# Moving the tile loads, the tile transposes and the routing steps of a fused mixture-of-experts and GRU kernel

## The chip, the cores and the metric

The kernel runs on one core of one Trainium2 chip. The metric is device time in microseconds (us). Three runs of the kernel before took 1331.42, 1333.41 and 1333.59 us; the median is 1333.41.

## The reference

The input x has 8 sequences of 512 positions with 256 channels, float32. Two layers are applied, each added to its input.

```
# layer 0, each of the 4096 tokens (C=256, HS=512, E=8 experts of HE=256, K=2)
shared = (silu(x @ w1) * (x @ w3)) @ w2
s      = sigmoid(concat(x, cond) @ router_W)          # 8 scores
pick the 2 experts with the largest s + router_bias
gates  = s_sel / sum(s_sel)        # 1/K where the sum is not over 1e-9
routed = sum_e combine[e] * (gelu(x @ W1e[e]) @ W2e[e])
x      = x + (shared + routed) / 3
# layer 1, a GRU over the 512 positions, H starts from cond
Z  = sigmoid(x_t @ Wxz.T + bxz + H @ Whz.T + bhz)
R  = sigmoid(x_t @ Wxr.T + bxr + H @ Whr.T + bhr)
H~ = tanh(x_t @ Wxh.T + bxh + (R * H) @ Whh.T + bhh)
H  = Z * H + (1 - Z) * H~
y_t = H @ Whq.T + bhq ;   out = x + y
```

## The kernel before

The tokens are cut into 32 tiles of 128 (16 positions of each of the 8 sequences). Iteration n of the main loop does the 16 recurrent steps s of tile n, and, in the gaps of these steps, layer 0 for later tiles, two tiles at a time. Such a pair p of tiles (2p, 2p+1) spans 32 recurrent steps. `place_of` gives for each step (n, s) the pair p and a number r from 0 to 31, here called the step number. For odd n, s = 5 to 15 is r = 0 to 10; for even n, s = 0 to 15 is r = 11 to 26; the first five steps of the next odd n are r = 27 to 31. Tables name the step number at which each piece of work is written: `ADD2` (adding an expert's output to x, L730), `SILU1` (silu of the shared part, L693), `RESIDUAL1` (L758), `BIAS2` (L743), `LATE_XT2`, `LOGITS2`, `BASE1`, `TANH1`, `ROUTE_AHEAD1` and `ROUTE1`. There is no scheduler: each engine runs its own stream in the order written.

One recurrent step goes so. PE multiplies the state by the R weights into `r_bank` and by the Z weights into `zc_bank` (L1075), then does four matmuls of layer 0 (`up_ps`, L963). ACT takes the tanh of `r_bank` (t_r, L574) and of z (L576). DVE transposes t_r (t_rT, L839), forms R*H (rhT, L842) and transposes the z factor (factors, L845). PE multiplies rhT into `zc_bank` (L1075). DVE does a middle piece of work if the tables name one, then terms (L854). ACT takes t_h (L594), DVE transposes it (L859) and a scan writes the new state hist (L862). PE fills the time with expert or projection products (L936), DVE with an end piece (an addition, a bias, a tile transpose), and the next step starts when hist is there.

Layer 0 needs each tile with channels in the partitions. For tiles 0 to 3 PE transposes it. For tiles 4 to 31, `load_late` (L377 to L385) reads 16 small blocks of x from HBM into a buffer of two tiles, `x_blocks`, and the tile itself in token order into `x_all`: 17 DMAs on SP's queue with one semaphore. The blocks are so arranged that one 128x256 transpose on DVE (L768) makes the tile's transpose of them. It is done for tile 2p+2 at step number 7 and for tile 2p+3 at step number 15.

SP's queue does, in each iteration n: wait for the gate inputs of tile n+1, store them (L410), read their first half back (`gate_rows(0)`, L393, four DMAs), store an output tile (L416), and read the second half back (`gate_rows(1)`, L393) once ACT has seeded the last step of tile n. The load of tile n+6 comes ahead of `gate_rows(1)` for odd n and behind it for even n. Ahead of the loop SP loads weights, then tile 4, then waits for the gate inputs of tile 0, stores them and reads them back, and loads tile 5.

Routing of a pair is 24 small DVE operations, each of which waits for the one before (`link`). They are middle pieces: twelve at step numbers 20 to 31 of the pair ahead, and twelve at 0, 1, 2, 4, 5, 9, 11, 12, 14, 15, 16 and 17. The gates must be there for `ADD2` at step number 17.

Of the kernel before, what the change touches and what calls it, by code (L numbers as in the profile page):

```python
# [17 lines left out]
def moe_then_gru(nc, x, cond, router_w, router_b, w1, w3, w2, we1, we2,  # L18
# [3 lines left out]
    ALU = mybir.AluOpType  # L22
# [14 lines left out]
    NG = 4  # L37
# [12 lines left out]
    with ctx:  # L50
# [92 lines left out]
        by_token = nc.dram_tensor("gate_inputs_by_token", [P, NG, RW], F32, kind="Internal").ap()  # L143


        ld_x = [sem(f"ld_x{i}") for i in range(2)]
        ld_router = sem("ld_router")
        ld_h0 = sem("ld_h0")
        ld_gru = sem("ld_gru")
# [9 lines left out]
        tr_done = sem("tr_done")  # L159
        tr_act = sem("tr_act")  # L160
        tr_dve = sem("tr_dve")
        ld_late = [sem(f"ld_late{i}") for i in range(2)]
# [54 lines left out]


        EARLY = 4
        WEIGHTS = [(0, "x", 0), (2, "x", 1), (4, "x", 2), (1, "h", 0), (3, "h", 1), (5, "h", 2), (6, "q", 0)]  # L220

        WSCALE = {"x": [1.0, 1.0, 1.0], "h": [1.0, 1.0, 0.5], "q": [1.0]}
# [78 lines left out]
        BIAS2 = {3: (0, -2), 4: (1, -2), 5: (2, -2), 9: (0, -1), 10: (1, -1), 11: (2, -1)}  # L301
        FINISH2, RESIDUAL1 = (6, 12), (7, 13)
        X_HIGH2, X_LOW2 = 26, 27
        LATE_XT2 = {7: 0, 15: 1}
        LOGITS2 = {14: (0, 0), 15: (0, 1), 16: (1, 0), 17: (1, 1)}
        BASE1, TANH1 = 18, 19
        ROUTE_AHEAD1 = list(range(20, SPAN))
        ROUTE1 = [0, 1, 2, 4, 5, 9, 11, 12, 14, 15, 16, 17]
        LATE_LOADS = NG * 2 * KC + 1
        def place_xT(t):  # L310

            return t if t < EARLY else EARLY + t % 4
# [1 line left out]
        def pair_xT(p):  # L314

            at = place_xT(2 * p)
            return xT_all[:, at:at + 2, :, :].rearrange("p n k t -> p (n k t)")

        def turn(t, g):
            return 2 * (NGR * (t // 2) + g) + t % 2  # L320

# [24 lines left out]
        def _(sp):  # L346
# [24 lines left out]
            for gate in range(GATES):  # L371
                for dst, src in ((bias_rows, gate_bx[gate]), (bias_h, gate_bh[gate])):
                    sp.dma_start(dst[:, :, COLS[gate]], src.rearrange("(a j n) -> a j n", a=1, j=NG)
                                 .to_broadcast([P, NG, GW])).then_inc(ld_bias, 16)
            sp.dma_start(bias_q[:, :], bhq.rearrange("(a c) -> a c", a=1).to_broadcast([P, C])).then_inc(ld_bias, 16)

            def load_late(t):  # L377

                for j in range(NG):
                    for b in range(2):  # L380
                        for k in range(KC):
                            src = x[b::2, t * TS:(t + 1) * TS, k * P + Q * j:k * P + Q * (j + 1)].rearrange("i t c -> t i c")
                            sp.dma_start(x_blocks[Q * j + TS * b:Q * j + TS * (b + 1), t % 2, k, :]
                                         .rearrange("t (i c) -> t i c", i=NG), src).then_inc(ld_late[t % 2], 16)
                sp.dma_start(x_all[:, t, :], x[:, t * TS:(t + 1) * TS, :]).then_inc(ld_late[t % 2], 16)  # L385

            load_late(EARLY)

            def gate_rows(half, done):

# [7 lines left out]
            sp.wait_ge(xs_zeroed, 1)  # L398
            gate_rows(0, xs_first)
            gate_rows(1, xs_second)  # L400
            sp.wait_ge(shared_ready, NSH)
            sp.wait_ge(we1_split, NE)
            load_late(EARLY + 1)

            def body(n, scan, proj, outs):
                if proj:
                    t = n + 1
                    sp.wait_ge(xp_ready, GATES * (t + 1))
                    sp.wait_ge(xs_second, 16 * NG * t)
                    sp.dma_start(by_token, xproj[:, :, :]).then_inc(xp_stored, 16)  # L410
                    sp.wait_ge(xp_stored, 16 * (t + 1))
                    sp.wait_ge(seeded_zc, TS * n + HALF)
                    gate_rows(0, xs_first)
                if outs:
                    sp.wait_ge(y_ready, n)
                    sp.dma_start(out[:, (n - 1) * TS:n * TS, :], y_out[:, :]).then_inc(out_stored, 16)  # L416
                late = n + EARLY + 2
                if late % 2 == 1 and late < NT:
                    sp.wait_ge(late_xT_ready, n + 1)
                    load_late(late)  # L420
                if proj:
                    sp.wait_ge(seeded_zc, TS * (n + 1))
                    gate_rows(1, xs_second)
                if late % 2 == 0 and late < NT:
                    sp.wait_ge(late_xT_ready, n + 1)
                    load_late(late)

            iterations(body)
            sp.wait_ge(out_stored, 16 * NT)
# [179 lines left out]
        def _(dve):  # L609
# [42 lines left out]
            def find_best(tiles, first):  # L652

                return [lambda: link(dve.tensor_reduce(best[:, tiles], sel[:, tiles, :], AX.X, ALU.max)),
                        lambda: link(dve.tensor_tensor(hit[:, tiles, :], sel[:, tiles, :], over_experts(best[:, tiles]), ALU.is_equal)),
                        lambda: link(dve.tensor_tensor(hit[:, tiles, :], hit[:, tiles, :], over_tiles(rank[:, :], tiles), ALU.mult)),
                        lambda: link(dve.tensor_reduce(best[:, tiles], hit[:, tiles, :], AX.X, ALU.max)),
                        lambda: link(dve.tensor_tensor(first[:, tiles, :], hit[:, tiles, :], over_experts(best[:, tiles]), ALU.is_equal))]

            def route(tiles):  # L660

                def no_first():
                    link(dve.scalar_tensor_tensor(sel[:, tiles, :], mask[:, tiles, :], -1e30, sel[:, tiles, :], ALU.mult, ALU.add))
# [59 lines left out]
            def accumulate(t, g):  # L723

                dve.wait_ge(dn_done, turn(t, g) + 1)
                if g > 0:
                    dve.wait_ge(acc_done, turn(t, g - 1) + 1)
                if g == 1 and t % 2 == 0:
                    dve.wait_ge(gates_ready, max(t // 2, 1))
                dve.scalar_tensor_tensor(x_all[:, t, :], dn_ps[t % 2][:, 0:C],  # L730
# [31 lines left out]
                shared_silu(p, u)  # L762
                shared_hidden(p, u)

            def late_xT(t):

                dve.wait_ge(ld_late[t % 2], 16 * LATE_LOADS * ((t - EARLY) // 2 + 1))
                dve.transpose(xT_all[:, place_xT(t), :, :].rearrange("p k t -> p (k t)"),  # L768
                              x_blocks[:, t % 2, :, :].rearrange("p k t -> p (k t)")).then_inc(late_xT_ready, 1)

            split_x(0)
            split_w13()
# [35 lines left out]
                add_bias(0, q)  # L808
            for u in range(NSH):
                shared(1, u)  # L810
            late_xT(EARLY)
            add_bias(1, 0)
            add_bias(1, 1)

            def late_routing(p, r):

                if r == BASE1 and EARLY <= 2 * p + 2 < NT:
                    add_base(p, slice(2 * p + 2, 2 * p + 4))
                if r in ROUTE_AHEAD1:
                    first_tile, at = 2 * p + 2, ROUTE_AHEAD1.index(r)  # L820
                elif r in ROUTE1:
                    first_tile, at = 2 * p, len(ROUTE_AHEAD1) + ROUTE1.index(r)
                else:
                    return
                if EARLY <= first_tile < NT:
                    ops = route(slice(first_tile, first_tile + 2))
                    assert len(ops) == len(ROUTE_AHEAD1) + len(ROUTE1)
                    ops[at]()

            def body(n, scan, proj, outs):  # L830
                for s in range(TS):
# [42 lines left out]
                    if r in LATE_XT2 and EARLY < 2 * p + 2 + LATE_XT2[r] < NT:  # L874
                        late_xT(2 * p + 2 + LATE_XT2[r])
                    if 0 < p + 1 < NPAIR and r == X_LOW2:
                        split_x(p + 1)

# [4 lines left out]
        def _(pe):  # L883
# [137 lines left out]
            def tile_logits(t, k):  # L1021

                if k == 0:
                    pe.wait_ge(late_xT_ready, t - EARLY + 1)
# [155 lines left out]
```

## Time and profile before

| What | Value |
|---|---|
| median of three runs | 1333.41 us |
| the profiled execution's own time | 1333.59 us |
| its span | 1331.5 us |
| PE busy | 1298.0 us, 97% |
| DVE busy | 1032.4 us, 78% |
| ACT busy | 803.2 us, 60% |
| mean granted TensorE clock | 0.998 |

The span runs from the first instruction to the last. In rows of a timeline the columns are start in us, duration in us, engine, line, operation, output<-input, and in brackets the engine's idle time before it and what ended it. The queue of SP shows the time in which it issues a DMA, not the transfer. A row with xN merges N instructions.

### The profile page before, as it was taken

Reading aid. Unit: us, or ns where it says so; the run is one execution under the profiler, and the core shown is the slowest. Engines: PE = TensorE matmul, PEld = TensorE weight load, DVE = VectorE, ACT = ScalarE, POOL = GpSimd, SP = SyncE. Lnnn points to the kernel's source line nnn. Section 1 sums busy time; section 2 is a strip of 40 time slices with the busy share of each in tenths; the row PEclk is TensorE's granted clock in tenths of the full one; section 3 lists DMA queues with packets and bytes.
Section 4 is the critical chain, followed back from the end, with each engine's and each line's share of the span. In section 5 each row is a group of like instructions: output and inputs, shape, how many; then the busy total and the mean of one; then the engine's idle time right before and its main releaser. Section 6 shows DMA issues by size and latency. Waiting matters only on the chain.

```text
span 1331.5 us, 84576 instructions
## 1 busy us (share of the span) xinstructions
PE 1298.0 (97%) x35702; PEld 886.2 (67%) x35702; DVE 1032.4 (78%) x6137; ACT 803.2 (60%) x4400; POOL 7.4 (1%) x26
## 2 busy tenths in 40 slices
PE   8999999999999999999999999999999999999886
PEld 7676666667666666767666676766666666666433
DVE  4568888788888878888887888878787887877765
ACT  4156666666666666666666666666666665666554
POOL 1000000000000000000000000000000000000000
PEclk9999999999999999999999999999999999999999
DMA  8121111112121111202111021111101111010110
GB/s 263 24 53 18 51 23 34 36 30 50 18 51 23 34 37 22 57 18 51 23 33 37 18 59 20 40 33 33 39 18 51 28 36 32 21 41 10 43 20 11
DMA packets 79250, 51.35 MB, mean 39 GB/s; under 512 B 43032, under 2 KB 74264, under 8 KB 78872
## 3 DMA queue, kind: packets, MB, share of 16 engines
q1 hardware_dynamic: 78872, 45.95, 14.7%
q8 instruction: 282, 4.62, 1.4%
q14 instruction: 96, 0.79, 0.2%
HBM read 29.13 MB, written 16.78 MB: 34 GB/s over the span
## 4 chain that ended last, share of the span: by engine, by line
PE 92%; DVE 3%; ACT 2%; SPq 1%; issue 1%; DMA 1%
PE up_ps L963 27%; PE zc_bank L1075 21%; PE dn_ps L936 21%; PE r_bank L1075 13%; PE misc L936 5%; PE aux L936 5%; DVE terms L859 1%; DVE t_rT L839 1%; ACT t_r L574 1%; ACT t_h L594 1%; DMA w_sb<-in_L_cond_w 1%; SPq L366 1%; DVE hist L862 1%; DVE rhT L842 0%; SPq L354 0%
## 5 line engine op out<-in xcount | busy, mean ns | idle before, releaser
L594 ACT ACTIVATE t_h<-zc_bank 128x32 f32<-128x32 f32 x1024 | 146.1, 195 | 231.5 <-PE zc_bank L1075 231.3
L574 ACT ACTIVATE t_r<-r_bank 128x32 f32<-128x32 f32 x1024 | 146.2, 195 | 220.6 <-PE r_bank L1075 208.8
L936 PE MATMUL dn_ps<-we_sb,hid_e 128*32 128x256 f32 x4096 | 267.6, 379 | 1.5 <-DVE x_all L730 1.2
L1075 PEld LDWEIGHTS r_bank<-whT,hist 128*8 128x8 f32 x8192 | 118.6, 88 | 186.1 <-DVE hist L862 181.5
L839 DVE STREAM_TRANSPOSE t_rT<-t_r 128x32 f32<-128x32 f32 x1024 | 156.1, 191 | 97.1 <-ACT t_r L574 60.9
L1075 PE MATMUL r_bank<-whT,hist 128*8 128x64 f32 x8192 | 211.8, 220 | 13.3 <-DVE hist L862 11.5
L859 DVE STREAM_TRANSPOSE terms<-t_h 128x32 f32<-128x32 f32 x1024 | 156.5, 192 | 76.4 <-ACT t_h L594 63.9
L1075 PE MATMUL zc_bank<-whT,rhT 128*8 128x64 f32 x8192 | 210.9, 220 | 4.8
L1075 PE MATMUL zc_bank<-whT,hist 128*8 128x64 f32 x8192 | 210.5, 219 | 1.1 <-issue 1.1
L1075 PEld LDWEIGHTS zc_bank<-whT,rhT 128*8 128x8 f32 x8192 | 117.8, 88 | 89.2 <-DVE rhT L842 28.1
L963 PE MATMUL up_ps<-x_high,we_low 128*128 128x256 f32 x512 | 157.1, 307 | 0.0
L963 PE MATMUL up_ps<-x_high,we_high 128*128 128x256 f32 x512 | 154.9, 302 | 0.0
L963 PE MATMUL up_ps<-x_low,we_high 128*128 128x256 f32 x512 | 154.0, 301 | 0.0
L524 ACT ACTIVATE zc_bank<-gru_raw 128x128 f32<-128x128 f32 x512 | 143.9, 281 | 16.1
L730 DVE SCALAR_TENSOR_TENSOR x_all<-dn_ps,gates_all,x_all 128x256 f32<-128x256 f32 x256 | 123.7, 484 | 35.5 <-PE dn_ps L936 11.2
L936 PEld LDWEIGHTS dn_ps<-we_sb,hid_e 128*32 128x32 f32 x4096 | 115.4, 110 | 47.7 <-DVE x_all L730 2.3
L862 DVE TENSOR_TENSOR_SCAN hist<-factors,terms 128x16 f32<-128x16 f32 x1024 | 145.1, 183 | 0.0
L1075 PEld LDWEIGHTS zc_bank<-whT,hist 128*8 128x8 f32 x8192 | 143.5, 90 | 2.0 <-issue 1.6
L845 DVE STREAM_TRANSPOSE factors<-a_row 128x64 f32<-128x64 f32 x512 | 126.3, 247 | 21.9 <-ACT a_row L585 2.7
L842 DVE SCALAR_TENSOR_TENSOR rhT<-t_rT,hist 128x8 f32<-128x8 f32 x1024 | 133.4, 168 | 0.0
L585 ACT ACTIVATE a_row<-t_z 128x64 f32<-128x64 f32 x512 | 125.7, 246 | 0.0
L576 ACT ACTIVATE t_z<-zc_bank 128x64 f32<-128x64 f32 x512 | 114.8, 224 | 1.9 <-PE zc_bank L1075 1.6
(117 smaller groups left out, 1696.7 us busy)
## 6 DMA issues: line engine op xcount, KB each, us to landing
gate_inputs_by_token<-gru_raw SPq DMA_DIRECT2D x32, 384.0 KB, 2.5
gru_raw<-gate_inputs_by_token SPq DMA_DIRECT2D x256, 48.0 KB
xT_all<-in_x SPq DMA_DIRECT2D x448, 8.0 KB
x_all<-in_x SPq DMA_DIRECT2D x32, 128.0 KB
out<-gru_raw SPq DMA_DIRECT2D x32, 128.0 KB
x_all<-in_L_cond_W1e SPq DMA_DIRECT2D x1, 2048.0 KB, 12.2
we_sb<-in_L_cond_W2e SPq DMA_DIRECT2D x1, 2048.0 KB, 12.9
xT_all<-in_L_cond_w SPq DMA_DIRECT2D x2, 512.0 KB, 6.1
```

What stands on the lines that cost most here:

```text
L524: act.activation(zc_bank[:, 0:2 * GW], xs[:, s, GW:RW], ACT.Copy).then_inc(seeded_zc, 1)
L574: act.activation(t_r[:, i, :], r_ps[:, i * Q:(i + 1) * Q], ACT.Tanh, scale=0.5).then_inc(tr_ready, 1)
L585: act.activation(a_row[:, :, :], t_z[:, :, :], ACT.Copy, bias=0.5, scale=-0.5).then_inc(a_ready, 1)
L594: act.activation(t_h[:, i, :], c_ps[:, i * Q:(i + 1) * Q], ACT.Tanh, scale=-1.0).then_inc(th_ready, 1)
L839: dve.transpose(t_rT[:, i, :], t_r[:, i, :]).then_inc(trT_done, 1)
L842: dve.scalar_tensor_tensor(rhT[:, i, :], t_rT[:, i, 0:B], 1.0, old[:, i, :], ALU.add, ALU.mult)\
L845: dve.transpose(factors[:, :, :, 1].rearrange("p i q -> p (i q)"), a_row[:, :, :].rearrange("p i q -> p (i q)"))\
L859: dve.transpose(terms[:, i, :, 0], t_h[:, i, :]).then_inc(thT_done, 1)
L862: dve.tensor_tensor_scan(hist[:, s, i, :, :].rearrange("p b e -> p (b e)"), factors[:, i, 0:B, :].rearrange("p b e -> p (b e)"), terms[:, ...
L936: done = pe.matmul(ps[Q * j:Q * (j + 1), col:col + cols], lhsT[:, Q * j:Q * (j + 1)], rhs, start=first, stop=last, tile_position=(0, Q * j ...
L963: done = pe.matmul(up_ps[place % 2][:, half * PAIR:(half + 1) * PAIR], w, (x_low if low_x else x_high)[:, p % 2, :, k, :], start=(m % UP_M ...
L1075: done = pe.matmul(ps[Q * j:Q * j + B, :], lhsT[:, k, :], whT[:, gate, k, j * GW:(j + 1) * GW], start=False, stop=(k == NI - 1), tile_posi ...
```

## The change

All 28 late tiles are loaded in token order ahead of the loop (eight, and after two waits the other twenty), and only the 16 blocks of each stay in the loop; they are now behind `gate_rows(1)` for odd n also. The blocks of tiles 4 and 5 are loaded ahead of the first store of the gate inputs. Each tile's transpose is cut in two of 128x128, at step numbers 2 and 7 for tile 2p+2 and at 13 and 15 for tile 2p+3. The router's products and what follows them are three steps later, and routing takes one operation in every step from 23 on, with one more, a copy, in it.

```
-        ld_x = [sem(f"ld_x{i}") for i in range(2)]
+        ld_x = [sem(f"ld_x{i}") for i in range(4)]
+        LATE_X = NT // 2 - 4
-        LATE_XT2 = {7: 0, 15: 1}
-        LOGITS2 = {14: (0, 0), 15: (0, 1), 16: (1, 0), 17: (1, 1)}
-        BASE1, TANH1 = 18, 19
-        ROUTE_AHEAD1 = list(range(20, SPAN))
-        ROUTE1 = [0, 1, 2, 4, 5, 9, 11, 12, 14, 15, 16, 17]
-        LATE_LOADS = NG * 2 * KC + 1
+        LATE_XT2 = {2: (0, 0), 7: (0, 1), 13: (1, 0), 15: (1, 1)}
+        LOGITS2 = {17: (0, 0), 18: (0, 1), 19: (1, 0), 20: (1, 1)}
+        BASE1, TANH1, ROUTE1 = 21, 22, 23
+        BLOCK_LOADS = NG * 2 * KC
+        ADD2_ROUTED = 17
...
             sp.dma_start(bias_q[:, :], ...).then_inc(ld_bias, 16)
-            def load_late(t):
+            load_x(2, slice(EARLY, LATE_X))
+            sp.wait_ge(shared_ready, NSH)
+            sp.wait_ge(we1_split, NE)
+            load_x(3, slice(LATE_X, NT))
+            def load_blocks(t):
...
-                sp.dma_start(x_all[:, t, :], x[:, t * TS:(t + 1) * TS, :]).then_inc(ld_late[t % 2], 16)
-            load_late(EARLY)
+            load_blocks(EARLY)
+            load_blocks(EARLY + 1)
...
             gate_rows(1, xs_second)
-            sp.wait_ge(shared_ready, NSH)
-            sp.wait_ge(we1_split, NE)
-            load_late(EARLY + 1)
...
                 if outs:
                     ...
-                late = n + EARLY + 2
-                if late % 2 == 1 and late < NT:
-                    sp.wait_ge(late_xT_ready, n + 1)
-                    load_late(late)
                 if proj:
                     sp.wait_ge(seeded_zc, TS * (n + 1))
                     gate_rows(1, xs_second)
-                if late % 2 == 0 and late < NT:
-                    sp.wait_ge(late_xT_ready, n + 1)
-                    load_late(late)
+                if EARLY <= n + EARLY + 2 < NT:
+                    sp.wait_ge(late_xT_ready, KC * (n + 1))
+                    load_blocks(n + EARLY + 2)
...
-                return [lambda: score_tiles(tiles), lambda: select(tiles), *find_best(tiles, mask), no_first,
-                        *find_best(tiles, first),
+                return [lambda: score_tiles(tiles), lambda: select(tiles), *find_best(tiles),
+                        lambda: link(dve.tensor_copy(mask[:, tiles, :], first[:, tiles, :])), no_first, *find_best(tiles),
...
+                if g == 0 and t in (EARLY, LATE_X):
+                    dve.wait_ge(ld_x[2 + (t == LATE_X)], 16 * ((LATE_X - EARLY) if t == EARLY else (NT - LATE_X)))
...
-            def late_xT(t):
-                dve.wait_ge(ld_late[t % 2], 16 * LATE_LOADS * ((t - EARLY) // 2 + 1))
-                dve.transpose(xT_all[:, place_xT(t), :, :]..., x_blocks[:, t % 2, :, :]...).then_inc(late_xT_ready, 1)
+            def late_xT(t, k):
+                dve.wait_ge(ld_blocks[t % 2], 16 * BLOCK_LOADS * ((t - EARLY) // 2 + 1))
+                dve.transpose(xT_all[:, place_xT(t), k, :], x_blocks[:, t % 2, k, :]).then_inc(late_xT_ready, 1)
...
-                if r in ROUTE_AHEAD1: ...
-                elif r in ROUTE1: ...
+                ahead = 1 if r >= ROUTE1 else 0
+                first_tile, at = 2 * (p + ahead), (r - ROUTE1) % SPAN
                 if EARLY <= first_tile < NT:
                     ops = route(slice(first_tile, first_tile + 2))
+                    assert ROUTE1 - SPAN + len(ops) <= ADD2_ROUTED
+                    if at < len(ops):
+                        ops[at]()
```

On SP's queue the head and one pair of iterations read so before: iterations 1 (odd) and 2 (even) are the rows from the second L410 on.

```order
L375 DMA bias_q<-in_L_cond_bhq 128x256
L383 DMA xT_all<-in_x 16x4x32 x16
L385 DMA x_all<-in_x 128x1x256
L396 DMA gate_inputs_by_token<-gru_raw 128x768
L393 DMA gru_raw<-gate_inputs_by_token 8x8x192 x8
L383 DMA xT_all<-in_x 16x4x32 x16
L385 DMA x_all<-in_x 128x1x256
L410 DMA gate_inputs_by_token<-gru_raw 128x768
...
L410 DMA gate_inputs_by_token<-gru_raw 128x768
L393 DMA gru_raw<-gate_inputs_by_token 8x8x192 x4
L416 DMA out<-gru_raw 8x16x256
L383 DMA xT_all<-in_x 16x4x32 x16
L385 DMA x_all<-in_x 128x1x256
L393 DMA gru_raw<-gate_inputs_by_token 8x8x192 x4
L410 DMA gate_inputs_by_token<-gru_raw 128x768
```

And so in the changed kernel:

```order
L375 DMA bias_q<-in_L_cond_bhq 128x256
L350 DMA x_all<-in_x 128x1x256 x28
L387 DMA xT_all<-in_x 16x4x32 x32
L400 DMA gate_inputs_by_token<-gru_raw 128x768
L397 DMA gru_raw<-gate_inputs_by_token 8x8x192 x8
L411 DMA gate_inputs_by_token<-gru_raw 128x768
...
L411 DMA gate_inputs_by_token<-gru_raw 128x768
L397 DMA gru_raw<-gate_inputs_by_token 8x8x192 x4
L417 DMA out<-gru_raw 8x16x256
L397 DMA gru_raw<-gate_inputs_by_token 8x8x192 x4
L387 DMA xT_all<-in_x 16x4x32 x16
L411 DMA gate_inputs_by_token<-gru_raw 128x768
```

In the head 28 tile loads and 32 block loads now stand ahead of the first store, where 17 DMAs stood; in an odd iteration the 16 block loads have moved from ahead of the last four reads to behind them.

On DVE, step number 13 of a pair, from the factors to the next step's t_rT, read so before:

```order
L845 STREAM_TRANSPOSE factors<-a_row 128x64
L758 TENSOR_TENSOR gru_raw<-gru_raw,x_all 128x256
L854 SCALAR_TENSOR_TENSOR terms<-factors,hist 128x2x8
L859 STREAM_TRANSPOSE terms<-t_h 128x32 x2
L862 SCALAR_TENSOR_TENSOR hist<-factors,terms 128x16 x2
L839 STREAM_TRANSPOSE t_rT<-t_r 128x32 x2
```

And so in the changed kernel:

```order
L841 STREAM_TRANSPOSE factors<-a_row 128x64
L757 TENSOR_TENSOR gru_raw<-gru_raw,x_all 128x256
L677 TENSOR_TENSOR score<-score,rden 128x16
L850 SCALAR_TENSOR_TENSOR terms<-factors,hist 128x2x8
L855 STREAM_TRANSPOSE terms<-t_h 128x32 x2
L858 SCALAR_TENSOR_TENSOR hist<-factors,terms 128x16 x2
L767 STREAM_TRANSPOSE xT_all<-xT_all 128x128
L835 STREAM_TRANSPOSE t_rT<-t_r 128x32 x2
```

A routing operation now follows the long middle piece, and the half transpose, which waits for the blocks, stands between the scan and t_rT. The same happens to the middle pieces of step numbers 3, 6, 7, 8 and 10; for step number 8 before and then now:

```order
L693 SCALAR_TENSOR_TENSOR gru_raw<-gru_raw,up_ps 128x256
L854 SCALAR_TENSOR_TENSOR terms<-factors,hist 128x2x8
```

```order
L690 SCALAR_TENSOR_TENSOR gru_raw<-gru_raw,up_ps 128x256
L673 TENSOR_SCALAR okay<-den 128x2
L850 SCALAR_TENSOR_TENSOR terms<-factors,hist 128x2x8
```

A routing operation has come between the silu and the terms.

## Rows read from the trace of the kernel before

**Rows 1.** The page: busy times by engine, and the chain's shares by engine.
```profile
PE 1298.0 (97%) x35702; PEld 886.2 (67%) x35702; DVE 1032.4 (78%) x6137; ACT 803.2 (60%) x4400; POOL 7.4 (1%) x26
...
PE 92%; DVE 3%; ACT 2%; SPq 1%; issue 1%; DMA 1%
```

**Rows 2.** Waits: engine, line, released by: us in total, times, longest.
```profile
PEld r_bank L1075 <- DVE hist L862: 181.5, 423, 1.0
```

**Rows 3.** Timeline of DVE in pair 6, step numbers 8 to 15.
```profile
459.39 0.16 DVE L854 SCALAR_TENSOR_TENSOR terms<-factors,hist 128x16 f32<-128x16 f32 x1
459.61 0.31 DVE L859 STREAM_TRANSPOSE terms<-t_h 128x32 f32<-128x32 f32 x2
...
460.86 0.30 DVE L839 STREAM_TRANSPOSE t_rT<-t_r 128x32 f32<-128x32 f32 x2 [0.40 <-ACT t_r L574]
...
461.56 0.13 DVE L677 TENSOR_SCALAR rden<-den 128x2 f32<-128x2 f32 x1
461.75 0.18 DVE L854 SCALAR_TENSOR_TENSOR terms<-factors,hist 128x16 f32<-128x16 f32 x1
...
464.02 0.38 DVE L693 SCALAR_TENSOR_TENSOR gru_raw<-gru_raw,up_ps 128x256 f32<-128x256 f32 x1
464.33 0.16 DVE L854 SCALAR_TENSOR_TENSOR terms<-factors,hist 128x16 f32<-128x16 f32 x1
464.51 0.30 DVE L859 STREAM_TRANSPOSE terms<-t_h 128x32 f32<-128x32 f32 x2
...
472.05 0.28 DVE L862 TENSOR_TENSOR_SCAN hist<-factors,terms 128x16 f32<-128x16 f32 x2
473.01 0.30 DVE L839 STREAM_TRANSPOSE t_rT<-t_r 128x32 f32<-128x32 f32 x2 [0.67 <-ACT t_r L574]
...
477.13 0.42 DVE L768 STREAM_TRANSPOSE xT_all<-xT_all 128x256 f32<-128x256 f32 x1
477.88 0.31 DVE L839 STREAM_TRANSPOSE t_rT<-t_r 128x32 f32<-128x32 f32 x2 [0.33 <-ACT t_r L574]
```

**Rows 4.** Timeline of DVE, iteration 2, step s = 14.
```profile
187.57 0.30 DVE L839 STREAM_TRANSPOSE t_rT<-t_r 128x32 f32<-128x32 f32 x2
```

**Rows 5.** Timeline of SP's queue, end of iteration 2.
```profile
189.20 1.31 SPq L393 DMA_DIRECT2D gru_raw<-gate_inputs_by_token  x4
190.56 9.67 SPq L383 DMA_DIRECT2D xT_all<-in_x  x16
```

**Rows 6.** The same queue, tile 24's blocks, then tile 25's and tile 29's.
```profile
815.86 8.29 SPq L383 DMA_DIRECT2D xT_all<-in_x  x16
...
849.09 9.57 SPq L383 DMA_DIRECT2D xT_all<-in_x  x16
...
1006.76 10.93 SPq L383 DMA_DIRECT2D xT_all<-in_x  x16
```

**Rows 7.** The same queue in the head.
```profile
3.27 1.27 SPq L350 DMA_DIRECT2D x_all<-in_x  x2
...
33.04 9.69 SPq L383 DMA_DIRECT2D xT_all<-in_x  x16
...
65.75 0.35 SPq L396 DMA_DIRECT2D gate_inputs_by_token<-gru_raw  x1
68.11 2.73 SPq L393 DMA_DIRECT2D gru_raw<-gate_inputs_by_token  x8
```

**Rows 8.** Timeline of ACT and of PE, the start of the recurrence.
```profile
73.36 0.23 ACT L516 ACTIVATE r_bank<-gru_raw 128x64 f32<-128x64 f32 x1 [1.17 <-DMA gru_raw<-gate_inputs_by_token]
...
74.40 0.41 PE L1075 MATMUL r_bank<-whT,hist 128*8 128x64 f32 x16
```

**Rows 9.** Timeline of PE, then one of its stretches with the granted clock (PEclk).
```profile
13.76 0.36 PE L963 MATMUL up_ps<-x_high,w_high 128*128 128x256 f32 x1 [3.47 <-DVE w_low L715]
...
15.10:18.40 3.30, 3.30 (x18) 3.30 (x17) 0.84 (x2) 0.67 (x2) 0.00 (x0) 0.50 1.03 313
```

**Rows 10.** Timeline of PE, pair 11, step number 16.
```profile
869.61 0.41 PE L1075 MATMUL zc_bank<-whT,hist 128*8 128x64 f32 x15 [0.66 <-issue]
```

More of the change, by code:

```diff
@@ L161, in moe_then_gru @@
         tr_dve = sem("tr_dve")
-        ld_late = [sem(f"ld_late{i}") for i in range(2)]
+        ld_blocks = [sem(f"ld_blocks{i}") for i in range(2)]
         late_xT_ready = sem("late_xT_ready")
@@ L383, in load_late @@
                             sp.dma_start(x_blocks[Q * j + TS * b:Q * j + TS * (b + 1), t % 2, k, :]
-                                         .rearrange("t (i c) -> t i c", i=NG), src).then_inc(ld_late[t % 2], 16)
-                sp.dma_start(x_all[:, t, :], x[:, t * TS:(t + 1) * TS, :]).then_inc(ld_late[t % 2], 16)
-            load_late(EARLY)
+                                         .rearrange("t (i c) -> t i c", i=NG), src).then_inc(ld_blocks[t % 2], 16)
+            load_blocks(EARLY)
+            load_blocks(EARLY + 1)
             def gate_rows(half, done):
@@ L650, in select, with find_best @@
                 link(dve.tensor_tensor(sel[:, tiles, :], score[:, tiles, :], over_tiles(rbias[:, :], tiles), ALU.add))
-            def find_best(tiles, first):
+            def find_best(tiles):
                 return [lambda: link(dve.tensor_reduce(best[:, tiles], sel[:, tiles, :], AX.X, ALU.max)),
@@ L662, in no_first @@
                 def no_first():
-                    link(dve.scalar_tensor_tensor(sel[:, tiles, :], mask[:, tiles, :], -1e30, sel[:, tiles, :], ALU.mult, ALU.add))
+                    link(dve.scalar_tensor_tensor(sel[:, tiles, :], first[:, tiles, :], -1e30, sel[:, tiles, :], ALU.mult, ALU.add))
                 def shares():
@@ L763, in shared @@
                 shared_hidden(p, u)
-            def late_xT(t):
-                dve.wait_ge(ld_late[t % 2], 16 * LATE_LOADS * ((t - EARLY) // 2 + 1))
-                dve.transpose(xT_all[:, place_xT(t), :, :].rearrange("p k t -> p (k t)"),
-                              x_blocks[:, t % 2, :, :].rearrange("p k t -> p (k t)")).then_inc(late_xT_ready, 1)
+            def late_xT(t, k):
+                dve.wait_ge(ld_blocks[t % 2], 16 * BLOCK_LOADS * ((t - EARLY) // 2 + 1))
+                dve.transpose(xT_all[:, place_xT(t), k, :], x_blocks[:, t % 2, k, :]).then_inc(late_xT_ready, 1)
             split_x(0)
@@ L810, in _ @@
                 shared(1, u)
-            late_xT(EARLY)
+            for k in range(KC):
+                late_xT(EARLY, k)
             add_bias(1, 0)
@@ L818, in late_routing @@
                     add_base(p, slice(2 * p + 2, 2 * p + 4))
[L819 to L824, printed above, removed]
+                ahead = 1 if r >= ROUTE1 else 0
+                first_tile, at = 2 * (p + ahead), (r - ROUTE1) % SPAN
                 if EARLY <= first_tile < NT:
                     ops = route(slice(first_tile, first_tile + 2))
-                    assert len(ops) == len(ROUTE_AHEAD1) + len(ROUTE1)
-                    ops[at]()
+                    assert ROUTE1 - SPAN + len(ops) <= ADD2_ROUTED
+                    if at < len(ops):
+                        ops[at]()
             def body(n, scan, proj, outs):
@@ L873, in body @@
                         finish_out(n - 1)
-                    if r in LATE_XT2 and EARLY < 2 * p + 2 + LATE_XT2[r] < NT:
-                        late_xT(2 * p + 2 + LATE_XT2[r])
+                    if r in LATE_XT2 and EARLY < 2 * p + 2 + LATE_XT2[r][0] < NT:
+                        late_xT(2 * p + 2 + LATE_XT2[r][0], LATE_XT2[r][1])
                     if 0 < p + 1 < NPAIR and r == X_LOW2:
@@ L1023, in tile_logits @@
                 if k == 0:
-                    pe.wait_ge(late_xT_ready, t - EARLY + 1)
+                    pe.wait_ge(late_xT_ready, KC * (t - EARLY + 1))
                     if t % 2 == 0:
```

## The prediction

> **What bounds the kernel now.** I read the page first. PE is busy 97% of the span and holds 92% of the chain [rows 1], so it looks as if only PE's work counted. The view of waits says otherwise: the weight loads of PE for the state product sat idle until DVE's scan, 423 times, 181.5 us in all [rows 2]. 423 of 512 steps start when DVE has written the state, and not when PE is free. (Matmul times are modelled, so a busy PE is not a full one.) A recurrent step takes about 2.43 us: the start of t_rT goes from 460.86 at step number 9 to 473.01 at 14, five steps in 12.15 us [rows 3]. The step is a loop: state product, z product and four layer-0 matmuls on PE, then rhT's product, tanh on ACT, transpose and scan on DVE, and back. So I ask of each moved piece whether it makes the scan, or t_rT, late.
>
> Then I read DVE inside its steps. Two places have different slack. Between the scan and the next t_rT DVE is idle for 0.67 us when it has no end piece, and for 0.33 us after a whole tile transpose of 0.42 us [rows 3]. That place can take one piece. Between the factors and the transposes of t_h it depends on the middle piece. With a long one (silu) terms starts 0.31 us after it and the transpose 0.18 us after terms (464.02, 464.33, 464.51), with no idle time in either row; at step number 8 the last distance is 0.22 [rows 3]. So a step with a long middle piece has 0 to 0.04 us to give.
>
> Last I read SP's queue: 16 block loads are issued in 9.67 us [rows 5], in 8.29 at the fastest and 10.93 at the slowest [rows 6]. That is four steps of the recurrence, and what follows them waits so long.
>
> **The blocks of odd tiles (adds a wait).** Blocks of tile n+6 for odd n were issued as soon as the output was stored (849.09 in iteration 19, [rows 6]) and used at step number 15 of the next iteration. Now they stand behind the last four reads, which wait for ACT's seed of the last step, and their first use is at step number 13. For even n this order stood already, and gives the offset: t_rT of s = 14 at 187.57 [rows 4], first read issued at 189.20, first block at 190.56 [rows 5]: 1.63 and 1.36 us. Laid on pair 6, where s = 14 of the odd iteration is step number 9:
> - t_rT at 460.86 [rows 3]; reads from 462.49; blocks from 463.85;
> - 16 issues at a mean of 9.5 (my choice beside the 9.67 and inside 8.29 to 10.93): to 473.35;
> - landed, and the semaphore seen: 1.6 us after the last issue, 474.95. The trace has no row for it. The store of 384 KB, issued in 0.35 us at 65.75, had landed by 68.11, 2.0 us after its issue; the first four of the eight reads at 68.11 were issued by about 69.45 and released ACT at 73.36, 3.9 us later [rows 7, 8]. A block is 8 KB, so I go a little under the store. The bounds are 0 and 3.9.
>
> DVE reaches the half transpose when the scan of step number 13 ends, 472.05 + 0.28 = 472.33 [rows 3], plus 0.31 us by the routing operations of step numbers 10 and 13 (below): 472.65. So it waits 2.3 us. The half transpose then takes 0.31 us (estimated between 0.30 for two of 32 columns and 0.42 for 256), and t_rT, which is queued behind it, starts at 475.29 in place of 473.01. Everything of the next step waits for t_rT: rhT, PE's product of it, the scan. The loss is 2.28 us, the cost of step numbers 10 and 13 included. It comes for tiles 7, 9, ... 31, so 13 times: 29.6 us. Bounds: with 8.29 and a landing of 0 the blocks are there at 472.14 and nothing is lost; with 10.93 and 3.9 it is 6.0 us, 78 in all. The semaphore is shared by all 16 blocks, so that the first half needs only half of them does not help. Behind the wait SP loses nothing that counts: the next store is issued at about the time it was.
>
> The Trainium skill, "DMA: Bandwidth & Descriptors", section "Anatomy of one DMA", puts a fixed cost of about 2.0 us on a DMA, most of it the receipt after the last byte. It says so of another issuing path than SP's. No row here splits a block's transfer; by 2.0 in place of 1.6 the sum would be 5 us more, and this is an estimate from that page.
>
> **The blocks of even tiles.** They are issued where they were and are now needed at step number 2, about seven steps (17 us) after the reads; 1.36 + 9.5 + 1.6 is 12.5. No cost.
>
> **Routing.** It leaves step numbers 16, 17 and 20 to 22 and comes to 3, 6, 7, 8, 10 and 13; one copy is added. Leaving gains nothing that I can see: the five steps from 9 to 13 hold three such operations (at 9, 11 and 12) and average 2.43 us, the pace of the rest. Coming costs: the operation starts 0.31 us after the long piece and terms 0.19 us after it (461.56, 461.75) [rows 3], so terms is later by about 0.18 us. Less the slack: 0.18 at 3, 0.14 at 6 and 7, and 0.09 at 8, where PE has six more matmuls and gives some more. That is 0.55 a pair, for pairs 2 to 15: 7.7 us. Steps 10 and 13 are in the waits above but for the last pair: 0.3. Together 8.0 us; bounds 0, and 6 x 0.18 x 14 = 15.
>
> **Halving the transposes, moving the router's products.** The half transposes go where no other end piece stands, 0.67 us of idle for 0.31 of work, and the old ones were covered too (0.33 left): 0. The products move from four steps with cover to four others: 0. 26 tile loads leave SP's queue in the loop, where only blocks and reads with time to spare waited for them: 0.
>
> **The head.** Two tile loads take 1.27 us, or 0.66 each with the gap [rows 7]; 28 take 18.5, and 32 blocks 2 x 9.69. From 33.04 this is 70.9, against 65.75 for the store before [rows 7]: 5.2 us late. The two waits added are over by then. PE's first state product started at 74.40 though the seed was written from 73.36 for 0.23 us, so 0.8 us of it is covered by projection work [rows 8]. 4.4 us reach the end. PE then sits idle for that long. After an idle time of 3.47 us its granted clock went to 0.50 in the stretch 15.10 to 18.40 (1.2 of 2.4 GHz) [rows 9], which costs half of 3.3, or 1.7; I take half of that as the chance of it, 0.8. Together 5.2; bounds 0 and 10 (tile loads held up by their own 3.7 MB).
>
> **The sum.** 1333.6 (the profiled execution) + 29.6 + 8.0 + 5.2 = 1376.4. This execution was 0.2 above the median, so 1376 us. Its own range is 1364 to 1388.
>
> **Rivals.**
> - The blocks are in time (12%). If issue goes at the fast end and landing is near nothing, step number 13 finds them. For it: the fastest issue. Against: the median one is over 9 us. Then step numbers 10 and 13 cost again, 0.32 x 14: 1333.6 + 7.7 + 4.5 + 5.2 = 1351.
> - The routing operations cost nothing (12%), because t_h is later than I read. 1376.4 - 8.0 = 1368.
> - The clock falls at each wait (8%). A wait leaves PE idle for some 2 us. For it: the one drop in rows 9. Against: that idle time was 3.47. 13 x 1.7 = 22 more: 1398. The Trainium skill, "TensorE: Matmul & The Clock Gate", section "Part 1: The HAM clock gate", has the clock halved once the engine has been idle; rows 9 agree with 0.50, and it is open whether 2 us is enough.
> - Faster (4%). PE lost time at places named issue, 0.66 us in one [rows 10], while the gate store and block loads ran beside them. If DMA traffic holds up the fetch of PE's instructions, fewer loads in the loop end it. I put it at eight such places, 5 us: 1329. This needs the blocks landed before DVE's 472.65, the head covered and routing free at once. It decides only if 16 issues and landing take under 8.8 us, against 11.1 in my sum.
> - No change (2%), the same with these stalls kept.
>
> My forecast has 62%. The range has to reach the first rival and leaves out the clock's and the last two: 1347 to 1391. What a measurement of this kernel can tell from no change is 0.2%, some 2.7 us. Faster 4%, within it 2%, slower 94%.
>
> **What would show it.** In the profile after: DVE's half transposes of odd tiles idle before them by 1 to 3 us, ended by the block loads, 13 times; t_rT late in step number 14 and the period there near 4.7 us; periods 0.1 to 0.2 us longer at 3, 6, 7 and 8, and unchanged at 20 to 22; the first store near 71 and the first state product near 79. If that wait is absent, the largest term is wrong; if it is over 4 us each, landing was sized wrong.

## The result and the profile after

The changed kernel takes 1379.43 us (median; 1375.3 to 1382.69), the kernel before 1333.50 in the runs beside it. The ratio is 1.0341, with a 95% interval of 1.0307 to 1.0377: slower by 3.4%, or 46 us. The forecast was 1376 us, in a range of 1347 to 1391. The profiled execution took 1377.21 us, its span is 1375.4: 43.9 us more than the span before.

The page of the changed kernel, busy times and then the chain's shares by engine and by line:

```profile
PE 1311.4 (95%) x35702; PEld 890.9 (65%) x35702; DVE 1035.4 (75%) x6180; ACT 804.2 (58%) x4400; POOL 7.1 (1%) x26
...
PE 74%; SPq 14%; DVE 4%; ACT 3%; DMA 3%; issue 2%
PE up_ps L959 21%; PE dn_ps L932 18%; PE zc_bank L1071 18%; PE r_bank L1071 11%; SPq L387 9%; PE misc L932 3%; PE aux L932 3%; DMA xT_all<-in_x 2%; SPq L350 2%; SPq L397 1%; DVE t_rT L835 1%; ACT t_r L571 1%; DVE terms L855 1%; SPq L373 1%; ACT t_h L591 1%
```

Against [rows 1], PE's busy share barely moved. The chain's did: SP's queue went from 1% to 14%, most of it the block loads (L387). A transfer's issue has come on the path.

The waits of the changed kernel (us in total, times, longest); its last row is what a block load took from issue to landing, 2.0 us:

```profile
PEld r_bank L1071 <- DVE hist L858: 185.8, 425, 1.0
...
PEld zc_bank L1071 <- DVE rhT L838: 56.9, 71, 3.5
DVE xT_all L767 <- DMA xT_all<-in_x: 33.5, 13, 3.9
PE zc_bank L1071 <- DVE rhT L838: 25.6, 13, 3.3
...
xT_all<-in_x SPq DMA_DIRECT2D x448, 8.0 KB, 2.0
```

The kernel before has no row of DVE for blocks, and for rhT's product this one only:

```profile
PEld zc_bank L1075 <- DVE rhT L842: 28.1, 56, 0.6
```

In the changed kernel DVE waits for blocks 13 times, 33.5 us in all, and PE waits 13 times for rhT, which stands behind them. The wait of PE for the scan is nearly what it was [rows 2]. Pair 6 shows the mechanism. SP's queue, then DVE, then PE:

```profile
481.27 2.08 SPq L397 DMA_DIRECT2D gru_raw<-gate_inputs_by_token  x4
483.40 9.36 SPq L387 DMA_DIRECT2D xT_all<-in_x  x16
```

```profile
479.66 0.30 DVE L835 STREAM_TRANSPOSE t_rT<-t_r 128x32 f32<-128x32 f32 x2 [0.36 <-ACT t_r L571]
...
491.03 0.28 DVE L858 TENSOR_TENSOR_SCAN hist<-factors,terms 128x16 f32<-128x16 f32 x2
494.03 0.31 DVE L767 STREAM_TRANSPOSE xT_all<-xT_all 128x128 f32<-128x128 f32 x1 [2.72 <-DMA xT_all<-in_x]
494.27 0.26 DVE L835 STREAM_TRANSPOSE t_rT<-t_r 128x32 f32<-128x32 f32 x2
```

```profile
494.69 0.41 PE L1071 MATMUL zc_bank<-whT,rhT 128*8 128x64 f32 x16 [2.10 <-DVE rhT L838]
494.92 1.73 PE L932 MATMUL dn_ps<-w_sb,hid 128*32 128x256 f32 x16
```

The reads start 1.61 us after t_rT of step number 9, the blocks are all issued at 492.76 (483.40 + 9.36), DVE has them at 494.03, 1.27 us later. From t_rT to t_rT over the same five steps it was 12.15 us [rows 3] and is 14.61: 2.46 us lost. The last row has a second loss in it. The same 16 products took 1.05 us before and now take 1.73. Their row in the kernel before:

```profile
473.76 1.05 PE L936 MATMUL dn_ps<-w_sb,hid 128*32 128x256 f32 x16
```

The granted clock of the changed kernel (third number from the end) behind this wait, and once it has recovered:

```profile
495.20:498.40 3.20, 3.20 (x52) 2.28 (x44) 1.77 (x12) 1.33 (x8) 0.00 (x0) 0.50 0.00 0
498.60:501.00 2.40, 2.40 (x69) 1.59 (x68) 1.24 (x9) 1.82 (x9) 0.00 (x0) 1.00 0.03 7
```

The first row is 1.2 of 2.4 GHz. It happens behind six of the 13 waits, and nowhere in the loop before; the mean granted clock of the profiled execution fell from 0.998 to 0.988.

Adding up the distances between starts of t_r over pairs 2 to 14 by step number tells where the 43.9 us are:

| Step numbers, pairs 2 to 14 | before, us | after, us | more |
|---|---|---|---|
| 14 and 15 | 63.7 | 98.1 | 34.4 |
| 3, 6, 7, 8, 10, 13 | 190.2 | 195.1 | 4.8 |
| all others | 765.7 | 765.2 | -0.5 |
| start of the first t_r | 74.9 | 79.4 | 4.5 |

The differences are taken before rounding. The remaining 0.7 us lie outside these pairs.

The head, SP's queue of the changed kernel:

```profile
33.49 19.87 SPq L350 DMA_DIRECT2D x_all<-in_x  x28
53.41 17.52 SPq L387 DMA_DIRECT2D xT_all<-in_x  x32
70.97 0.42 SPq L400 DMA_DIRECT2D gate_inputs_by_token<-gru_raw  x1
```

The store goes out at 70.97 in place of 65.75 [rows 7].

### The profile page after: what moved, and what is told of

It is laid out like the page before. It is cut to its first block, busy times and chain, and to the rows that moved or that the text cites. A ratio compares the mean times of both kernels' runs of the same rounds, so it can differ in the third digit from the quotient of the medians.

```text
span 1375.4 us, 84635 instructions
## 1 busy us (share of the span) xinstructions
PE 1311.4 (95%) x35702; PEld 890.9 (65%) x35702; DVE 1035.4 (75%) x6180; ACT 804.2 (58%) x4400; POOL 7.1 (1%) x26
## 4 chain that ended last, share of the span: by engine, by line
PE 74%; SPq 14%; DVE 4%; ACT 3%; DMA 3%; issue 2%
PE up_ps L959 21%; PE dn_ps L932 18%; PE zc_bank L1071 18%; PE r_bank L1071 11%; SPq L387 9%; PE misc L932 3%; PE aux L932 3%; DMA xT_all<-in_x 2%; SPq L350 2%; SPq L397 1%; DVE t_rT L835 1%; ACT t_r L571 1%; DVE terms L855 1%; SPq L373 1%; ACT t_h L591 1%
## 5 line engine op out<-in xcount | busy, mean ns | idle before, releaser
L513 ACT ACTIVATE r_bank<-gru_raw 128x64 f32<-128x64 f32 x512 | 114.3, 223 | 4.0 <-DMA gru_raw<-gate_inputs_by_token 3.8
```

## The experiments

### The old order of the blocks

```
+                if n % 2 == 1 and EARLY <= n + EARLY + 2 < NT:
+                    ...; load_blocks(n + EARLY + 2)      # ahead of gate_rows(1)
                 if proj:
                     gate_rows(1, xs_second)
-                if EARLY <= n + EARLY + 2 < NT:
+                if n % 2 == 0 and EARLY <= n + EARLY + 2 < NT:
```

> The changed kernel with one edit: in odd iterations the 16 block loads of tile n+6 are issued ahead of the last four reads again, as in the kernel before. Theory (the waits for the blocks of odd tiles cost the most): the 13 waits before the half transposes are gone, with the clock's drops behind them; 1377 - 13 x 2.1 - 5 = 1345 us, within 3. Rival 1 (the waits only take the place of time lost elsewhere, in the routing or in PE): under 10 us is gained, 1368 or more. Rival 2 (the reads of the gate inputs now come late behind the blocks and the steps wait for them): the waits go but ACT waits for the reads, above 1352.

Measured: 1342.78 us, 1.0061 of before (1.0047 to 1.0075). The waits of this kernel, the only row left of rhT's product:

```profile
PEld zc_bank L1074 <- DVE rhT L841: 28.4, 57, 0.6
```

This is nearly the row of the kernel before again (28.1 us, 56 times). There is no row of DVE for blocks any more, and no drop of the clock in the loop. The order of the queue in odd iterations holds 36.7 of the 46 us, with what follows from it.

### The same loads, used two steps later

```
-        LATE_XT2 = {2: (0, 0), 7: (0, 1), 13: (1, 0), 15: (1, 1)}
+        LATE_XT2 = {2: [(0, 0)], 7: [(0, 1)], 15: [(1, 0), (1, 1)]}
```

> The changed kernel with one edit: both half transposes of an odd tile at step number 15, none at 13; the loads stay behind the reads. Theory (what counts is the distance from issue to first use): the blocks, which came up to 3.9 us late at 13, are there at 15, 4.9 us later; the waits are gone, 1377 - 28 - 5 = 1345 us, like the kernel with the old order of the loads. Rival (the half transposes, not their wait, cost; or two end pieces in one step are too many): more than 1350, or step number 16 longer by 0.2 us or more.

Measured: 1344.27 us, 1.0071 (1.0056 to 1.0085). There are no waits for blocks. Step number 15 now has two half transposes as its end piece. Its median period is 2.43 us, and that of step number 16, which starts behind them, is 2.44, as in the kernel before. The loads can stay where the change put them if their first use is two steps later; so what counts is the distance from issue to use, and not the place on the queue.

### The same loads, used one step earlier

```
-        LATE_XT2 = {2: (0, 0), 7: (0, 1), 13: (1, 0), 15: (1, 1)}
+        LATE_XT2 = {2: (0, 0), 7: (0, 1), 12: (1, 0), 15: (1, 1)}
```

> The changed kernel with the first half transpose of an odd tile one step earlier, at step number 12. Theory (a wait lasts until SP has issued the blocks and they have landed, a time fixed to step number 9): each wait is one step, 2.4 us, longer, and the recurrence loses 2.4 us each, 32 in all: 1410 us. After a wait of that length the granted clock falls more often than the 6 times in 13 of the changed kernel; if each time, about 7 times 0.6 us on top: 1414. Rival (the waits are set by DVE or PE, not by SP): no longer, 1379 us.

Measured: 1420.90 us, 1.0646 (1.0626 to 1.0665). The wait row and, of pair 6, PE's product behind it and the clock after it:

```profile
DVE xT_all L767 <- DMA xT_all<-in_x: 56.4, 13, 5.1
...
506.79 0.61 PE L1071 MATMUL zc_bank<-whT,rhT 128*8 128x64 f32 x16 [3.74 <-DVE rhT L838]
...
506.90:509.60 2.70, 2.70 (x60) 1.73 (x58) 1.18 (x8) 0.57 (x3) 0.00 (x0) 0.50 0.02 6
```

The mechanism held, the size did not: 41 us more than the changed kernel, where one step and the clock were put at 32 to 36. The clock now fell behind all 13 waits, mostly for a longer stretch than in the changed kernel. DVE's idle time for the blocks grew by 22.9 us only (56.4 for 33.5); step number 12 has an end piece already, and the transpose stands behind it. How the 41 us divide between the wait and the clock was not worked out.

### Fewer and larger block loads

```
-                        for k in range(KC):
-                            src = x[b::2, ..., k * P + Q * j:k * P + Q * (j + 1)].rearrange("i t c -> t i c")
-                            sp.dma_start(x_blocks[..., t % 2, k, :]..., src)
+                        src = x[b::2, ...].rearrange("i t (k j c) -> j t k i c", k=KC, j=NG)[j]
+                        sp.dma_start(x_blocks[..., t % 2, :, :]..., src)
```

> The changed kernel with the 16 block loads of a tile made 8: one DMA brings both halves of the channels, 16 KB each, in the same runs of 128 bytes. Theory A (issue costs 0.6 us a DMA): 16 issues in 9.5 us become 8 in 4.8, the blocks land before step number 13 and the waits are gone: 1345 us, and less by 4 in the head, 1341. Theory B (issue costs by the number of runs in it): 8 issues still take over 9 us and the time is 1379.

Measured: 1342.09 us, 1.0064 (1.0050 to 1.0079). SP's queue of this kernel in an odd iteration:

```profile
229.79 1.31 SPq L396 DMA_DIRECT2D gru_raw<-gate_inputs_by_token  x4
231.15 6.43 SPq L386 DMA_DIRECT2D xT_all<-in_x  x8
```

8 issues take 6.43 us here and 5.86 in an even iteration, where 16 took 9.4 to 9.7. With the same runs of 128 bytes an issue went from 0.6 to 0.7 or 0.8 us while its bytes doubled. Theory A is nearer, though 4.8 us was too little: by these figures about two thirds of the 9.5 us go with the number of DMAs, an estimate from two points. It is enough for the blocks to be there; no wait for them is left. The head is shorter too (the store at 66.90).

### What the waits cost through the clock

```
+                    if scan and r == 14 and 2 <= p < NPAIR - 1:
+                        pe.wait_ge(y_bias_done, n)
+                        warm(12)          # products of zeros into aux, not used
```

> The changed kernel with 12 products of zeros (1.4 us of PE's time, into a bank that is free there) in step number 14 of pairs 2 to 14, ahead of rhT's product, so that PE is busy for part of each wait for the blocks. They compute nothing that is used. Theory (six of the 13 waits are followed by 3.4 us at a granted clock of 0.50, because PE sat idle in them; each costs about 1 us in step numbers 14 and 15): the clock stays at 1.00 behind the waits, and the time is 1379 - 5 = 1374 us, at most 1376. Rival (the drops of the clock cost nothing, as the steps there wait for DVE): no drops and the same 1379; or the drops stay, and so does the time.

Measured: 1382.56 us, 1.0360 (1.0345 to 1.0375). The mean granted clock was 0.994 and there was no drop in the loop. The time is the changed kernel's, within the intervals, and not 1374 us. My size for the products, 1.4 us, was wrong:

```profile
414.14 2.84 PE L885 MATMUL aux<-zeros 128*128 128x128 f32 x24
```

They outlast most of the waits: no step number 14 is under 5.11 us here, and the shortest of the changed kernel was 3.27. With half of them:

> As the run with 12 products of zeros, with 6. The 12 took 2.84 us in the trace and not 1.4, so they outlasted most of the waits (no step number 14 was under 5.11 us) and hid what the clock gave back. 6 take 1.42 us, less than 12 of the 13 waits. Theory (the clock's drops come from PE's idle time in the waits and cost 4 to 5 us in all): no drops, or one or two, step number 15 back at 2.43 us, and 1379 - 4 = 1375 us. Rival (1.4 us of work in the wait is not enough to keep the clock): drops and time as in the changed kernel, 1379.

Measured: 1372.07 us, 1.0276 (1.0262 to 1.0290). Of this kernel PE's products and DVE's wait in one pair, the row of all waits, and the mean clock:

```profile
491.65 1.50 PE L885 MATMUL aux<-zeros 128*128 128x128 f32 x12
...
492.59 0.31 DVE L767 STREAM_TRANSPOSE xT_all<-xT_all 128x128 f32<-128x128 f32 x1 [2.05 <-DMA xT_all<-in_x]
...
DVE xT_all L767 <- DMA xT_all<-in_x: 40.0, 13, 3.8
...
core 0: 1375.1 us, clock 0.997
```

There was no drop in the loop. Work that computes nothing made the kernel 7.4 us faster by the medians; the ratios say 8.7, and with their intervals 4 to 14. The profiled pair of executions says the same by another way: step numbers 14 and 15 took 98.1 us for 33.5 us of DVE's waits in the changed kernel, and 96.2 us for 40.0 here. Less the waits this is 64.6 and 56.2, or 8.4 us for the clock. So of the 36.7 us that hang on the order some 8 are the clock's.

The changed kernel's own trace shows it pair by pair, without the added products:

| Pairs 2 to 14 | step numbers 14 and 15, less DVE's wait, us | PE idle before rhT's product, us |
|---|---|---|
| changed kernel, the seven without a drop | 4.32 to 4.34 | 0.77 to 2.05, and 3.00 in pair 2 |
| changed kernel, the six with a drop | 5.61 to 5.79 | 2.01 to 3.27 |
| with 6 products of zeros, all 13 | 4.31 to 4.35 | 0.10 to 1.84 |

A drop costs 1.3 to 1.5 us, six of them 8.3. The length of PE's idle time alone does not tell which wait has one: 3.00 and 2.05 us went without, 2.01 did not. What decides between them is not shown.

### Routing alone

The kernel before, with `ROUTE1 = 23`, the copy and the consecutive operations, and nothing else of the change.

> The kernel before with the changed kernel's routing alone: one operation in every step from 23 on, with the copy, and the router's products and the loads where they were before. Theory of the prediction: 0.09 to 0.18 us for each of the step numbers 3, 6, 7, 8, 10 and 13, 14 pairs, 12 us: 1345 us. Theory from the profile of the changed kernel (medians of these steps longer by 0.09, 0.06, 0.06, 0.01, 0.09 and 0.07): 0.38 x 14 = 5 us: 1338.5 us. Rival (the operations are hidden and the longer steps of the changed kernel come from its loads): 1333 to 1334.

Measured: 1337.88 us, 1.0026 (1.0014 to 1.0037), 3.5 us. The median periods of step numbers 3, 6, 7, 8, 10 and 13 are longer by 0.09, 0.06, 0.06, 0.01, 0.09 and 0.07 us, as in the changed kernel. That is 0.38 a pair, 5.3 us over 14 pairs; the times say 2 to 5. Both are under half of the 12 us that the first theory gives for these six. Step number 8 of the changed kernel shows which reading failed:

```profile
477.84 0.38 DVE L690 SCALAR_TENSOR_TENSOR gru_raw<-gru_raw,up_ps 128x256 f32<-128x256 f32 x1
478.15 0.15 DVE L673 TENSOR_SCALAR okay<-den 128x2 f32<-128x2 f32 x1
478.38 0.17 DVE L850 SCALAR_TENSOR_TENSOR terms<-factors,hist 128x16 f32<-128x16 f32 x1
478.47 0.30 DVE L855 STREAM_TRANSPOSE terms<-t_h 128x32 f32<-128x32 f32 x2
```

The transposes of t_h start 0.09 us after terms. In [rows 3] they started 0.18 to 0.22 after it, which I had read as the least distance. It was not. ACT's row of step number 10 in the kernel before, where terms is at 464.33 and the transposes at 464.51:

```profile
464.28 0.28 ACT L594 ACTIVATE t_h<-zc_bank 128x32 f32<-128x32 f32 x2 [0.46 <-PE zc_bank L1075]
```

t_h was still being written, and it was what the transposes waited for, by an amount too small for the view to print as idle time. In the kernel before the first of them starts 0.03 us after the end of the first t_h in each of the six step numbers (medians of pairs 2 to 14). In the changed kernel it starts 0.09 to 0.13 us after it, and 0.09 us after terms.

### The head alone

The changed kernel with `load_blocks(EARLY + 1)` behind the first reads.

> The changed kernel with one edit: the blocks of tile 5 are loaded behind the first store and its reads again; the 28 tile loads and the blocks of tile 4 stay ahead. Theory (the head costs 4.5 us, because the store waits for SP to issue 60 loads): the store goes out near 63 to 66 us instead of 70.97, the first state product follows PE's own work without idling, near 77, and the time is 1377 - 2 = 1375 us; the part of the head that comes from the lower clock at 24 to 31 us stays, if it falls there again. Rival (the tile loads cost too, through the DMA queues): the first state product is still near 79 and the time is 1377 or more.

Measured: 1378.96 us, 1.0338 (1.0315 to 1.0361): no gain that can be measured. The head did nearly what was expected: the store went out at 67.59 us for 63 to 66, the first state product at 76.23 for 77. SP's queue, PE's first state product, and DVE's waits:

```profile
53.32 8.21 SPq L387 DMA_DIRECT2D xT_all<-in_x  x16
67.59 0.35 SPq L399 DMA_DIRECT2D gate_inputs_by_token<-gru_raw  x1
...
76.23 0.41 PE L1071 MATMUL r_bank<-whT,hist 128*8 128x64 f32 x16
...
DVE xT_all L767 <- DMA xT_all<-in_x: 39.2, 14, 4.8
```

The first state product is 2.7 us earlier than the changed kernel's 78.94. Tile 5's blocks, issued later, are now late as well, a 14th wait of 0.76 us. The 13 others came to 38.4 us in this execution, with eight drops of the clock, for 33.5 and six in the changed kernel's. Why is not shown. The 2 to 4 us expected from the head lie inside the interval of the two ratios, so the times neither confirm nor refute them.

### Loads and halves without routing and order

The kernel before with the tile loads ahead of the loop and the half transposes, and the old routing, router products and block order.

> The kernel before with three parts of the change alone: the 28 tiles loaded in token order ahead of the loop, the half transposes at step numbers 2, 7, 13 and 15, and 26 tile loads fewer in it. Routing, the router's products and the order of the blocks on SP's queue are those of before (tile 5's blocks behind the first reads again). Theory (these parts cost and bring nothing in the loop): 1334 to 1336 us, the loop the same as before, and tile 5's blocks, issued late in the head, make one wait of 1 to 2 us. Rival (the tile loads, taken out of the loop, give PE's instruction fetch room): 1329 or less, without the steps of over 3 us near step number 16.

Measured: 1333.32 us, 0.9998 (0.9987 to 1.0008). These parts together cost or bring no more than 1.7 us. Tile 5's blocks made the one wait that was expected, 1.5 us long. The rival (fewer loads in the loop help PE's instruction fetch), which asked for 1329 or less, falls.

### Candidates for the fastest

The kernel before with 8 block loads a tile in place of 16:

> The kernel before with the 16 block loads of a tile made 8, nothing else. Theory (block loads are hidden there, whatever they cost SP): no change, 1333 to 1335 us. Rival (the DMAs' own work holds up the gate reads or PE's instruction fetch): 1328 to 1331.

Measured: 1332.45 us, 0.9984 (0.9975 to 0.9992): 1 to 3 us faster. That is between the two ranges of times expected: no change was narrowly wrong, and the rival's gain was not reached. The reason is not settled. One trace (a span of 1327.8) has one step of over 3 us at step number 16, where the trace of the kernel before has three, but such steps come and go between executions. The same with the tile loads ahead and the half transposes:

> A candidate for the fastest: the kernel before with the 28 tiles loaded ahead of the loop, the half transposes, and 8 block loads a tile in place of 16, with routing and the order of the queue as before. Theory (loads are hidden in either form; what the 8 loads brought, 0.998 of the time of before, adds to nothing of the other parts): 1330 to 1333 us. Rival (the blocks' 8 loads, moved into the head, or the tile loads, cost something there): 1334 or more.

Measured: 1334.10 us beside 1335.32, 0.9989 (0.9979 to 0.9998). The time alone would be the rival's (1334 or more), but the ratio is the theory's, as the kernel before took 1335.32 beside it; the two are not told apart. It is no better than the plain one with 8 loads. No median ratio here is under 0.998.

## Why the prediction was right, and where it was not

**What bounds the kernel** held: the recurrence, with no slack for what makes t_rT late. All 13 waits lie where they were forecast, and their removal in three ways (old order, later use, fewer DMAs) leaves 1.0061, 1.0071 and 1.0064.

**The blocks of odd tiles.** Forecast 2.28 us a wait, 29.6 in all. Measured 34.4 in step numbers 14 and 15 of the profiled pair, 36.7 in the medians. Its parts on pair 6: the reads 1.61 us after t_rT for 1.63; the reads took 2.08 for 1.31; issues 9.36 for 9.5; landing 1.27 for 1.6; t_rT 2.46 late for 2.28. Over the 13 odd tiles issue took 9.7 us in the mean (8.0 to 11.2) and landing 1.6 (1.2 to 2.8), which spreads the waits from 1.4 to 3.9 us. These errors are small. The missing term is the clock. I gave it 8% as a rival, with a drop behind each wait at 1.7 us; it fell behind six, at 1.4 each, and costs about 8 us in all. It should have stood in the sum. Without it the waits are 26 to 29 us, as forecast. I also had a row against the rival, the idle time of 3.47 us before the one drop [rows 9]; in pair 6 the clock fell behind an idle time of 2.10. The Trainium skill's rule on the halved clock ("TensorE: Matmul & The Clock Gate", section "Part 1: The HAM clock gate"), which I left open for such waits, agrees with the 0.50 of the rows above.

**Landing.** The 2.0 us that the Trainium skill ("DMA: Bandwidth & Descriptors", "Anatomy of one DMA") has for a DMA issued from GpSimd agrees with these loads of SP's queue, if it is counted from the start of the issue: the page of the profile has 2.0 us for these loads from issue to landing. Counted from the end of the issue, as I did for the comparison, the 1.27 us of pair 6 is less.

**The even tiles** cost nothing, as forecast. Their distance was miscounted, on the safe side: step number 2 is nine steps after that t_rT, and not seven. The blocks of tile 8 had landed at 209.15 and were used at 218.76.

**Routing.** Forecast 8.0 us, and 12.2 for all six step numbers; measured 3.5 alone, 4.8 in the table. The like of the 8.0, without step numbers 10 and 13, is about 3 us (0.09 + 0.06 + 0.06 + 0.01 a pair). Sign and places were right, the size over twice too large, by the slack of some 0.1 us that I took for none. Leaving the other steps brought nothing, as forecast.

**The halves, the router's products, the tile loads in the loop:** 0 forecast, 0.9998 measured for the halves and the loads. The router's later products were not tried by themselves; the step numbers they left and came to have the old periods within the -0.5 us of the table.

**The head.** Forecast 5.2, of it 0.8 for the clock; measured 4.5. The store was forecast at 70.9 and went out at 70.97, in part by luck: the 28 tile loads took 19.87 us for 18.5, and the 32 block loads 17.52 for 19.4. The wait of 4.4 us forecast for PE was an idle time of 1.75, and no drop of the clock stands behind it. PE itself was late by 2.6 us (its last projection product started at 76.15; before, at 73.54), and its clock was at 0.50 for a second stretch, near 24 to 31 us. Kernels with the head of before had such a stretch too, the one with the new routing alone and the one with 8 block loads, so I don't count it to the change; the 4.5 us of one execution is uncertain by that much. Over the traces of nine kernels the first t_r starts at 74.9, 75.2 and 76.1 us with the head of before and at 78.2 to 79.9 in six with the changed one: 3.7 us between the means.

The sum of 42.8 us against 46 came out well partly by luck: the routing's excess (about 5) stood against over half of the clock's 8. What is left when the waits are gone (0.6 to 0.7%, 8 to 9 us) is about what routing and head measured, 3.5 and 4.

## What to carry to other kernels

Before a load is moved on a queue, add its issue time (16 small DMAs were 9.5 us, four steps of the recurrence) and its landing to the event it now stands behind, and compare with the first use; a use two steps later was worth as much as the old order. Where the wait leaves TensorE idle for 2 us or more, count the clock as well: in the changed kernel six of eight such waits had a drop, at 1.4 us each, over a quarter on top of all the waits; in the trace of the head run a drop stood behind 1.81 us too. And read slack from steps where the engine is known to be late; a short distance with no idle time printed need not be the shortest.

## What had not been expected of the hardware

- With 1.5 us of products of zeros in each wait the granted clock stayed at 1.00 in the loop, and the kernel was 7.4 us faster; with 2.84 us of them it stayed there too, and nothing was gained (1382.56 us for 1379.43).
- The issue of small DMAs on SP's queue is costly, and goes more by their number than by their size: 0.6 us for one of 8 KB, 0.7 to 0.8 for one of 16 KB with twice the runs of 128 bytes.
- 24 rows of TensorE stand for 12 products of float32 zeros, 128 columns wide, 2.84 us: 0.24 us each.
